# Reordering the start of a graph layer kernel and the row scalings of its late tiles

## What was changed

On SP the key and value weights are loaded first, then the vectors and the other weights, and the edges last; the middle part of each edge array is cut into 96 rows and one row in place of 97 rows. The raw edge words take the place of tiles 5 to 16 of `xres` in place of `stg`. VectorE forms the edge words in tile 0, and each step of the sort is one tile later. The setup is reordered on ScalarE, VectorE and TensorE, with waits of its own for each weight; the low parts of the router and projection weights are made in tile 0. GpSimd issues the first load of `x` ahead of its constants, loads 2 pairs ahead of the loop in place of 3, and takes the roots of the late tiles after the loop over tiles 0 to 23. In the late tiles the row scalings stand ahead of the table copies. Each engine still copies four of the eight groups; copies 5 and 7 have semaphores of their own.

```diff
-        erow_i = stg[:].rearrange("p a c -> p (a c)")[0:ER, 0:3 * EROW].rearrange("p (a b) -> p a b", a=3)
+        erow_i = xres[:, EDGE_AT:EDGE_AT + 12, :].rearrange("p a c -> p (a c)")[0:ER, 0:3 * EROW].rearrange(
+            "p (a b) -> p a b", a=3)
...
+        def copied(k, j):
+
+            if j in (5, 7):
+                return (tbl_five if j == 5 else tbl_seven), k + 1
+            return (tbl_dve, 2 * k + j // 2 + 1) if j % 2 else (tbl_act, 4 * k + j // 2 + 1)
...
         def _(sp):
+            wqkv_r = Wqkv.rearrange("(c p) n -> p c n", p=P)
+            sp.dma_start(wkv_raw[:], wqkv_r[:, :, C:3 * C]).then_inc(wkv_in, 16)
             sp.wait_ge(cleared, 1)
-            for a, v in ((src_r, src), (rel_r, rel), (dst_r, dst), (norm_r, norm.rearrange("e a -> (e a)"))):
-                first = EROW - SHIFT * P
-                mid = first + (ER - 2) * EROW
-                sp.dma_start(a[0:1, SHIFT * P:EROW], v[0:first].rearrange("(a e) -> a e", a=1)).then_inc(edges_in, 16)
-                sp.dma_start(a[1:ER - 1, :], v[first:mid].rearrange("(p e) -> p e", e=EROW)).then_inc(edges_in, 16)
-                sp.dma_start(a[ER - 1:ER, 0:E - mid], v[mid:E].rearrange("(a e) -> a e", a=1)).then_inc(edges_in, 16)
-
-            sp.wait_ge(cleared, 2)
...
-            sp.dma_start(wkv_raw[:], wqkv_r[:, :, C:3 * C]).then_inc(mixw_in, 16)
-            sp.dma_start(wg1_raw[:], Wg1.rearrange("(c p) n -> p c n", p=P)).then_inc(mixw_in, 16)
+            sp.dma_start(wg1_raw[:], Wg1.rearrange("(c p) n -> p c n", p=P)).then_inc(vec_in, 16)
             sp.dma_start(wq_raw[:], wqkv_r[:, :, 0:C]).then_inc(mixw_in, 16)
             sp.dma_start(wp_raw[:], Wproj.rearrange("(c p) n -> p c n", p=P)).then_inc(mixw_in, 16)
+            sp.dma_start(b2s[:], b2).then_inc(mixw_in, 16)
+            sp.dma_start(wg2[:], Wg2).then_inc(mixw_in, 16)
+            sp.wait_ge(cleared, 2)
+            for a, v in ((src_r, src), (rel_r, rel), (dst_r, dst), (norm_r, norm.rearrange("e a -> (e a)"))):
+                first = EROW - SHIFT * P
+                mid = first + (ER - 3) * EROW
+                last = mid + EROW
+                sp.dma_start(a[0:1, SHIFT * P:EROW], v[0:first].rearrange("(a e) -> a e", a=1)).then_inc(edges_in, 16)
+                sp.dma_start(a[1:ER - 2, :], v[first:mid].rearrange("(p e) -> p e", e=EROW)).then_inc(edges_in, 16)
+                sp.dma_start(a[ER - 2:ER - 1, :], v[mid:last].rearrange("(a e) -> a e", a=1)).then_inc(edges_in, 16)
+                sp.dma_start(a[ER - 1:ER, 0:E - last], v[last:E].rearrange("(a e) -> a e", a=1)).then_inc(edges_in, 16)
...
             def tile_act(k, i, b, nxt, rows=(), begin=False):
+                if 1 in rows:
+                    early_high(k, i, b, 1)
                 act.wait_ge(kv_mm, k + 1)
...
-                if 1 in rows:
-                    early_high(k, i, b, 1)
                 act.wait_ge(hg_pre, k + 1)
                 act.activation(hgn[:, 1, :], hgn[:, 0, :], ACT.Gelu).then_inc(hg_act, 1)
-                if isinstance(k, int) and k < STAGES:
-                    swap_halves(k)
+                if isinstance(k, int) and 1 <= k <= STAGES:
+                    swap_halves(k - 1)
                 table_out(k, 0)
-                table_out(k, 2)
                 if 2 in rows:
                     early_high(k, i, b, 2)
+                if 3 in rows:
+                    early_high(k, i, b, 3)
+                table_out(k, 2)
                 if nxt:
                     xt_high(*nxt)
...
-                table_out(k, 4)
-                if 3 in rows:
-                    early_high(k, i, b, 3)
-                table_out(k, 6)
                 if begin or rows and nxt:
                     early_high(*nxt, 0)
-
+                table_out(k, 4)
+                table_out(k, 6)
+
+            act.wait_ge(wkv_in, 16)
+            act.copy(wkvg[:, HI, :, 0:2 * C], wkv_raw[:]).then_inc(setup_act, 1)
+            split_hi(0)
+            act.wait_ge(dve_chain, WG1_READY)
+            act.copy(wkvg[:, HI, :, 2 * C:2 * C + G], wg1_f[:]).then_inc(setup_act, 1)
             xt_high(0, 0, 0)
-            act.wait_ge(dve_chain, MIXW_READY)
             act.wait_ge(setup_pe, 3)
+            act.copy(wqt[:].rearrange("p c n -> p (c n)"), bank[6][:]).then_inc(setup_act, 1)
+            for n in range(1, 4):
+                split_hi(n)
+            act.copy(rwh[:, HI], rwt[:]).then_inc(setup_act, 1)
+            act.wait_ge(mixw_in, 64)
+            act.copy(wproj[:, HI], wp_raw[:]).then_inc(setup_act, 1)
...
+            def edge_words():
+
+                dve.wait_ge(edges_in, 16 * 16)
+                ch.inc(dve.scalar_tensor_tensor(out=words[0][:, 0:EROW], in0=src_r, scalar=float(R), in1=rel_r,
+                                                op0=ALU.mult, op1=ALU.add))
+                ch.inc(dve.tensor_copy(words[0][:, EROW:2 * EROW], dst_r))
+                ch.link(dve, dve.tensor_scalar(known, src_r, float(KNOWN * P), None, ALU.is_lt))
+                dve.tensor_tensor_scan(rank, known, known, 0.0, ALU.add, ALU.max).then_inc(edges_used, 1)
...
             def tile_dve(k, i, b, tall, nxt, rows=(), begin=False):
-                plain = isinstance(k, int) and k < K2
+                plain = not late_tile(k)
+                if 1 in rows:
+                    early_prepare(k, i, b, 1)
                 dve.wait_ge(hg_mm, k + 1)
...
-                if 1 in rows:
-                    early_prepare(k, i, b, 1)
                 if nxt:
                     layer_norm(*nxt)
                 if plain:
                     ahead(k, 0)
-                table_out(k, 1)
                 if 0 in rows:
                     early_add(k, i, b, 0)
                 if 2 in rows:
                     early_prepare(k, i, b, 2)
+                table_out(k, 1)
+                if 1 in rows:
+                    early_add(k, i, b, 1)
+                if 3 in rows:
+                    early_prepare(k, i, b, 3)
                 table_out(k, 3)
...
-                if 1 in rows:
-                    early_add(k, i, b, 1)
                 dve.wait_ge(kv_cp, 2 * k + 2)
...
-                if 3 in rows:
-                    early_prepare(k, i, b, 3)
-                table_out(k, 5)
-                if plain:
-                    ahead(k, 2)
                 if 2 in rows:
                     early_add(k, i, b, 2)
                 if begin or rows and nxt:
                     early_prepare(*nxt, 0)
+                table_out(k, 5)
+                if plain:
+                    ahead(k, 2)
+                if 3 in rows:
+                    early_add(k, i, b, 3)
                 table_out(k, 7)
...
-            layer_norm(0, 0, 0)
+            stats_of(0, 0)
+            key_value_low()
+            normalise(0, 0, 0)
+            columns_of_vectors()
             split_lo(0)
             xt_low(0, 0)
+            gate_low()
             for n in range(1, 4):
                 split_lo(n)
...
             turn(0, 0)
+            gate_bias()
+            query_turn()
             pe.wait_ge(dve_chain, MIXW_READY)
```

More of the change, by code:

```diff
@@ L70, in gps_layer @@
     STAGES = 10
+    EDGE_AT = 5
     PAD_DST = -100000
@@ L251, in gps_layer @@
         consts = sem("consts")
+        wkv_in = sem("wkv_in")
+        edges_used = sem("edges_used")
+        proj_lo = sem("proj_lo")
         cleared = sem("cleared")
@@ L287, in gps_layer @@
         tbl_dve = sem("tbl_dve")
+        tbl_five = sem("tbl_five")
+        tbl_seven = sem("tbl_seven")
         tbl_st = [sem(f"tbl_st{h}") for h in range(2)]
@@ L390, in early_adds, with late_tile @@
             return 3 * early_tile(k, i, b, r) + 1 + r % 2
+        def late_tile(k):
+            return not isinstance(k, int) or k >= K2
+        def copied(k, j):
+            if j in (5, 7):
+                return (tbl_five if j == 5 else tbl_seven), k + 1
+            return (tbl_dve, 2 * k + j // 2 + 1) if j % 2 else (tbl_act, 4 * k + j // 2 + 1)
         def early_rows(k):
@@ L436, in stores @@
                 for h in range(2):
-                    sp.wait_ge(tbl_act, 4 * k + 2 * h + 2)
-                    sp.wait_ge(tbl_dve, 4 * k + 2 * h + 2)
+                    sp.wait_ge(*copied(k, 4 * h + 2))
+                    sp.wait_ge(*copied(k, 4 * h + 3))
+                    if h:
+                        sp.wait_ge(*copied(k, 5))
                     sp.dma_start(table_rows[:, bass.ds(k, 1), h * R // 2 * C:(h + 1) * R // 2 * C].rearrange(
@@ L446, in _ @@
             table_rows = table.rearrange("(k p r) c -> p k (r c)", p=P, r=R)
-            with sp.Fori(0, NP) as i:
+            for k in range(K2):
+                stores(k, k // 2, k % 2)
+            with sp.Fori(K2 // 2, NP) as i:
                 stores(2 * i, i, 0)
@@ L456, in load_slots @@
                                  ).then_inc(kv_in[s], 16)
-            sp.wait_ge(dve_chain, MIXW_READY)
-            sp.wait_ge(setup_pe, 3)
-            sp.wait_ge(setup_act, 5)
+            sp.wait_ge(proj_lo, 1)
```

(178 more changed lines are left out.)

21 lines of the change are left out of this document (removed).

## The program it belongs to

```python
xn = layernorm(x)
# relations: one 256x256 product per relation, one row per edge, summed at the destination
transformed = einsum('ni,rio->rno', xn, weight)            # 16 x 6250 x 256
msg = transformed[rel_type, src] * norm
gnn = segment_sum(msg, dst, num_segments=N)
# mix: q, k, v = xn @ Wqkv; k = softmax over the nodes; context = k^T v per head
mix = (q @ context) * sigmoid(gelu((layernorm(xn) * ln_g + ln_b) @ Wg1 + bg1) @ Wg2 + bg2) @ Wproj + bproj
x = x + gnn + mix
# experts: top 2 of 8 by softmax of the router's logits
x = x + sum_e combine[:, e] * (gelu(layernorm(x) @ w1[e] + b1[e]) @ w2[e] + b2[e])
```

## Baseline

| | before |
|---|---|
| median of 3 runs | 1960.06 us |
| the profiled execution, its time | 1958.46 us |
| the profiled execution, its span | 1956.9 us |
| TensorE matmul busy (PE) | 1741.1 us, 89% |
| VectorE busy (DVE) | 1352.4 us, 69% |
| ScalarE busy (ACT) | 959.0 us, 49% |
| GpSimd busy (POOL) | 1017.3 us, 52% |
| granted TensorE clock, mean of the span | 0.975 |
| PE busy, 0 to 80 us | 0 us |
| PE busy, 200 to 400 us | 200.00 us |
| PE busy, 500 to 800 us | 272.26 us (91.24, 89.50 and 91.52) |
| PE busy, 1300 to 1957 us | 640.49 us |
| the chain that ended last, by engine | PE 75%, issue 6%, DVE 6%, SP's queue 4%, ACT 3%, DMA 2% |

### Its profile

The page is one execution under the profiler, slowest core; times in us unless marked ns, Lnnn a source line. Parts: engine busy times, 40 slices in busy tenths (PEclk is TensorE's granted clock), DMA queues, the critical chain, the costliest instruction groups (busy, mean ns, idle before and its releaser), DMA issues.

```text
span 1956.9 us, 39189 instructions
## 1 busy us (share of the span) xinstructions
PE 1741.1 (89%) x10903; PEld 1529.1 (78%) x10903; DVE 1352.4 (69%) x3331; ACT 959.0 (49%) x2190; POOL 1017.3 (52%) x1132
## 2 busy tenths in 40 slices
PE   0099999989898999888667999999999999999998
PEld 0078888877676777767556999999999999999998
DVE  0276745426666766666467888888888888888885
ACT  0244422224444444443345666666666666666664
POOL 1023331256676676665345666666665665666540
PEclk9999999999999999999777999999999999999999
DMA  3145565556666665666764233333332332323320
GB/s 121 41 155 226 218 231 209 200 190 230 206 220 209 209 227 188 222 206 196 273 207 116 86 94 96 93 93 89 99 95 87 99 90 90 99 87 93 101 58 14
DMA packets 106519, 286.92 MB, mean 147 GB/s; under 512 B 19656, under 2 KB 40989, under 8 KB 93923
## 3 DMA queue, kind: packets, MB, share of 16 engines
q1 hardware_dynamic: 57698, 166.68, 22.8%
q0 software_dynamic: 40032, 110.39, 20.4%
q10 hardware_dynamic: 8736, 9.20, 1.4%
HBM read 148.88 MB, written 137.32 MB: 146 GB/s over the span
## 4 chain that ended last, share of the span: by engine, by line
PE 75%; issue 6%; DVE 6%; SPq 4%; ACT 3%; another core or an unknown queue 2%; DMA 2%; DVEq 1%; POOL 1%; ACTq 0%; POOLq 0%
PE bank L1482 60%; PE bank L1604 3%; PE bank L1525 3%; SPq L412 3%; PE bank L1605 2%; PE bank L1526 2%; PE bank L1665 1%; PE bank L1625 1%; DMA slot<-kv_d 1%; PE bank L1577 1%; ACT mh_a L779 1%; DVE ml_a L1140 1%; DVE xtp L1333 1%; DVE ml L1293 1%
## 5 line engine op out<-in xcount | busy, mean ns | idle before, releaser
L691 POOL DMA_INDIRECT stg<-table,idxcur x495 | 527.3, 1065 | 365.8 <-PE bank L1605 161.0
L1482 PE MATMUL bank<-wreg,xt 128*128 128x512 f32 x2352 | 588.1, 403 | 2.4 <-issue 1.7
L1482 PEld LDWEIGHTS bank<-wreg,xt 128*128 128x128 f32 x2352 | 440.8, 192 | 99.1 <-issue 2.0
L589 POOL DMA_INDIRECT raw<-table,idxa x297 | 304.2, 1024 | 165.6 <-issue 87.8
L1482 PE MATMUL bank<-tt,wreg 128*128 128x256 f32 (+1 forms) x2400 | 321.9, 283 | 1.3 <-issue 1.1
L1482 PE MATMUL bank<-wreg,ht 128*128 128x256 f32 x2352 | 319.0, 284 | 0.0
L1482 PEld LDWEIGHTS bank<-tt,wreg 128*128 128x128 f32 x2400 | 298.2, 189 | 10.6 <-issue 8.8
L1482 PEld LDWEIGHTS bank<-wreg,ht 128*128 128x128 f32 x2352 | 294.6, 188 | 8.3 <-issue 8.3
L756 ACT COPY stg<-bank 128x512 f32<-128x512 f32 x196 | 115.0, 587 | 373.5 <-PE bank L1482 330.2
L1032 DVE COPY stg<-bank 128x512 f32<-128x512 f32 x196 | 134.5, 688 | 169.3 <-PE bank L1482 151.7
L920 ACT ACTIVATE raw<-bank,cols 128x256 f32<-128x256 f32 (+1 forms) x400 | 164.8, 463 | 171.4 <-PE bank L1482 136.7
(11 more groups left out here) (188 smaller groups left out, 2269.2 us busy)
## 6 DMA issues: line engine op xcount, KB each, us to landing
table<-stg SPq DMA_DIRECT2D x98, 1024.0 KB
kv_d<-kvs SPq DMA_DIRECT2D x49, 257.0 KB
slot<-kv_d SPq DMA_DIRECT2D x49, 257.0 KB
xt_d<-xt SPq DMA_DIRECT2D x49, 256.0 KB
xtp<-xt_d SPq DMA_DIRECT2D x24, 512.0 KB
stg<-table,idxcur POOLq DMA_INDIRECT x495
xres<-in_x POOLq DMA_DIRECT2D x24, 256.0 KB, 3.3
out_x<-xres SPq DMA_DIRECT2D x24, 256.0 KB
```

The source lines that it names most:

```text
L589: pool.indirect_dma_start(ring_a[:, r * EARLY + j, :], None, table[0:LIMIT, :], bass.IndirectOffsetOnAxis(ap=idxa[:, at:at + 1], axis=0)). ...
L691: pool.indirect_dma_start(stg[:, (s % 4) * SUP + j, :], None, table, bass.IndirectOffsetOnAxis(ap=idxcur[:, at:at + 1], axis=0)).then_inc( ...
L1482: mm = pe.matmul(dst, stat(a, c), mov(b, c), start=(n == 0), stop=(n == 3 * chunks - 1))
```

## On the chip

Run time went down by 4.7%.

The changed kernel takes 1864.63 us (median of 10 runs, 1859.85 to 1871.34); the kernel before took 1956.76 us in the same comparison (10 runs, 1945.53 to 1973.71). The ratio is 0.953, 95% interval 0.9498 to 0.9562: about 92 us less. The profiled execution has a span of 1860.5 us, against 1956.9 us.

The account below looks back on a forecast made before the run. TensorE was taken to set the end, working nearly without a gap from tile 0. From 1960 us, 65 us at the start and 15 us in the late tiles were subtracted, giving 1880 us, range 1858 to 1904 us.

Parts of the forecast that it names:

- Nothing between tile 0 and the end can hide the start: Whole kernel: TensorE works nearly without a gap from tile 0, so time before tile 0 adds in full.
- The 97 rows go through one transfer engine: Start: the edge queue moves about 26 GB/s for some 45 us because 97 rows seem to use one engine.
- First product at 28 us, less 4 us for the edge words in tile 0: 65 us: Start: first product moves from 97 to 28 us; edge words holding VectorE in tile 0 cost 4; 65 us saved.
- scalings ahead of the copies win back 15 of the some 48 us: 25 late tiles, about 500 us: scalings placed ahead of copies save 15 of some 48 us of TensorE waits.
- The caution that later copies can hold the four banks: Late tiles: copies that come later can hold the four banks instead, so only 15 of some 48 us counted.
- The strongest way to a slower time: 96 rows on one engine, start gains only 15 us; copies cost 2 us per late tile: 1995 us; slower by over 1%: 0.02.

## Afterwards

### Why the prediction was right

The time was forecast as 1880 us (1858 to 1904), and it is 1864.63 us, against 1956.76 us before; the ratio is 0.953 (0.9498 to 0.9562).

The main cause is shown by two runs. In the kernel before, the middle of each of four edge arrays was loaded as 97 rows of 4 KB in one transfer, the queue moved 26 GB/s for some 45 us, and TensorE's first product of tile 0 waited until 97.02 us. With the cut into 96 rows and one row as the only change, the first product started at 41.17 us and the kernel took 1911.51 us beside 1959.87 us. With the rest of the change and the 97 rows kept, it took 1904.27 us: VectorE stood 30.92 us in tile 0 for the edges. At the end of tile 3 the cut alone is worth 54.6 us, the new order alone 22.6 us, and both 68.7 us; so the two overlap, and once the cut is made the order adds some 14 us (68.7 - 54.6). It loads the weights first and lets tile 0 start before the edge words are formed; how much each of these brings was not tried.

Point by point:

- *Nothing between tile 0 and the end can hide the start.* Right. TensorE needs 232.96 us from tile 3 to 20 before and after, and with the cut alone the 54.6 us saved at tile 3 are still there at the end, where the span of that execution is 57.0 us shorter.
- *The 97 rows go through one transfer engine.* That the row count sets the rate is shown: the rate is 26 GB/s with 97 rows in both orders, and with 96 rows in the old order VectorE had all the edges at 22.02 us. That the slow rate is one engine's fits the DMA share of the kernel before, 30 to 60 us (the last two numbers are the mean busy share of the 16 DMA engines and the GB/s):

```profile
30.00:60.00 30.00, 0.00 (x0) 0.00 (x0) 0.00 (x0) 0.00 (x0) 0.00 (x0) 1.00 0.06 26
```

A share of 0.06 is what one of 16 engines gives when it is always busy (1/16); the view does not name the engine. The Trainium skill, in "DMA: Bandwidth & Descriptors", section "Why a DMA increments its semaphore by 16 and not by 1", says that a transfer is spread over the largest number of engines, up to 16, that divides the outermost dimension (of those larger than one) of both its source and its destination: 16 for 96 partitions, one for 127. By that rule 97, a prime, gets one engine; the trace agrees, with the share of 0.06 and with 26 GB/s against some 250 to 390 GB/s in busy slices of the changed kernel.

- *First product at 28 us, less 4 us for the edge words in tile 0: 65 us.* The product starts at 27.13 us, but the way there is not the one of the sum, which let the relation weights be in by 17 us, the other weights 4 us later, and the splits take 8 us. The key and value weights, now issued first, landed 4.3 us after their issue at 1.05 us; ScalarE, which converts them, was still issuing the eight loads of the relation weights, for 17.67 us (7.54 us in the kernel before), and began at 20.05 us. That this comes near 17 + 4 us is luck. The edge words cost less than was taken off: tiles 0 to 3 take 47.93 us against 47.10 us. The saving is 68.7 us.
- *Late tiles: scalings ahead of the copies win back 15 of the some 48 us that TensorE waits there.* In time the term was too small: the 24 steps from tile 24 to 48 fell from 480.59 to 459.98 us, 20.6 us. With the old order of scalings and copies put back into the changed kernel it took 1890.88 us, 26 us more, and TensorE waited 39.8 us in 400 us for the scalings in place of 8.0 us. Counted in waits the term was too large: in these steps TensorE's idle time fell from 48.3 to 39.2 us only, 9.1 us. The rest is mostly busy time, which the forecast did not count on: for the same 10903 matmuls of the whole kernel TensorE is busy 1741.1 us before, 1730.4 us after, and 1740.9 us with the old order put back; why is not shown. So the size of this term is in part luck. The caution that later copies can hold the four banks is not borne out: TensorE has a new wait of 17.5 us in 400 us, which the old order does not have, but nearly all of it at the relation products stands between the matmuls of one product, where the kernel has no wait for a copy. What holds TensorE there stays open.
- *Left out: the roots.* The sum had no term for GpSimd's roots of the late tiles, which were moved behind its loop. Before, they stood ahead of the roots of tile 22, so that VectorE waited 7.18 us until GpSimd came to those, and tiles 20 to 23 took 49.19 us; after, they take 40.75 us. The wait in the kernel before:

```profile
404.92 0.41 DVE L1023 TENSOR_SCALAR xn<-xres,mva,rstda 128x256 f32<-128x256 f32 x1 [7.18 <-POOL rstda L540]
```

With this part alone moved in the kernel before, the same 8.4 us were saved there, but from tile 3 on the last tile still ended 8.9 us later, and that one execution took 1967.45 us, no faster than before. So in the old order of the late tiles this part did not pay; what it is worth in the new order was not measured.

The sum was therefore short in two terms, 3.7 us at the start and 5.6 us in the late tiles, and it lacked the 4.6 us from tile 20 to 24 and the 2.5 us behind the late tiles that the traces show; together 16 us, by the one execution of each trace.

The strongest way to a slower time was that 96 rows still go through one engine and that late copies hold TensorE 2 us per tile. Neither happened. The first product and the edge words came without a wait for the edges, and the waits ahead of the sums of the late tiles fell from 38.4 to 12.0 us in 400 us, more than the new wait of 17.5 us, nearly all of which stands where the kernel waits for no table copy.

### What to carry to other kernels

When an engine waits long for a small load, look at the rate of its queue before its place in the program: four edge loads of 388 KB held VectorE for 74.71 us, at some 26 GB/s, because of a row count, and one row split off brought over half of the gain. Only behind that is it worth reordering the loads, and the two gains overlap. Where one engine's scaling and its bank copies both feed TensorE, put first what TensorE meets next, and read afterwards which wait took the place of the old one, and whether it stands where the kernel waits at all. And a local gain, such as 8.4 us in three tiles, is counted only at the end of the stage that follows.

### What the runs showed of the hardware

The issue itself was slow: on the queue of SP one 97-row transfer took 13.96 us to issue, and one of 96 rows 0.32 us, so that everything behind it in that queue was issued late. A slow transfer also delayed one of another queue: with the 97 rows issued while the relation weights came in, ScalarE waited 10.40 us for the last chunk of those, at 43.76 us, where in the changed kernel ScalarE converted the last three chunks from 27.56 us on, in 5.50 us and one after the other. And a power over 128x25 elements, with which GpSimd takes the roots, took 4.35 us (0.57 us over 128x1); with two of them ahead of the roots of tile 22, tiles 20 to 23 took 8.4 us more. This is its timeline in the changed kernel, where they stand behind the roots of tile 23:

```profile
346.52 4.35 POOL L582 TENSOR_TENSOR rstda<-vea,small 128x25 f32<-128x25 f32 x1
...
351.98 4.35 POOL L586 TENSOR_TENSOR s2a<-vea,small 128x25 f32<-128x25 f32 x1
...
356.50 0.41 DVE L1047 TENSOR_SCALAR xn<-xres,mva,rstda 128x256 f32<-128x256 f32 x1 [0.79 <-POOL s2a L586]
```
